# Cross attention on one core: probabilities transposed on VectorE in 32x32 blocks and put in place by transfers through HBM

**Trace summary.** How to read it: one execution, slowest core, us unless ns; L and a number is a source line. 1 busy time by engine, 2 the same in 40 slices (tenths; PEclk the granted TensorE clock), 3 DMA queues, 4 the chain that set the end, 5 groups by cost and what they waited for, 6 DMA issues and landing times. The chain is left out here.

```text
span 2264.9 us, 51063 instructions
## 1 busy us (share of the span) xinstructions
PE 2168.5 (96%) x21341; PEld 1793.5 (79%) x21344; DVE 906.1 (40%) x2303; ACT 946.2 (42%) x1716; POOL 783.1 (35%) x603
## 2 busy tenths in 40 slices
PE   7999999999999999999999999999999667699999
PEld 6788888888888888888888888888887436478887
DVE  4333333333333343333333333333334476544433
ACT  3344453435252635352526263535444333333322
POOL 4433433344333433443444244433432005022222
PEclk9999999999999999999999999999999876699999
DMA  4111112111110111012111110111110400022211
GB/s 159 39 38 56 36 41 66 31 43 49 48 52 22 49 48 54 22 47 61 40 35 46 51 50 25 54 44 48 38 36 13 178 0 2 23 89 98 93 65 47
DMA packets 70997, 115.39 MB, mean 51 GB/s; under 512 B 47184, under 2 KB 48848, under 8 KB 68464
## 3 DMA queue, kind: packets, MB, share of 16 engines
q1 hardware_dynamic: 69520, 109.98, 15.3%
q10 hardware_dynamic: 1248, 2.14, 0.3%
HBM read 103.69 MB, written 8.42 MB: 49 GB/s over the span
## 5 line engine op out<-in xcount | busy, mean ns | idle before, releaser
L458 ACT ACTIVATE b_kT<-b_kv,b_kb 128x366 f32<-128x366 f32 (+2 forms) x320 | 169.6, 530 | 656.9 <-PE b_kv L820 649.2
L818 PE MATMUL b_kv<-b_hi,w_hi 128*128 128x366 f32 (+2 forms) x1280 | 428.8, 335 | 15.0 <-DVE w_lo L676 15.0
L819 PE MATMUL b_kv<-b_lo,w_hi 128*128 128x366 f32 (+2 forms) x1280 | 399.7, 312 | 0.0
L820 PE MATMUL b_kv<-b_hi,w_lo 128*128 128x366 f32 (+2 forms) x1280 | 398.0, 311 | 0.0
L598 DVE COPY b_V<-b_kv 122x512 f32<-122x512 f32 (+2 forms) x208 | 143.7, 691 | 588.8 <-PE b_kv L842 413.5
L642 DVE CUSTOM_DVE_ANT_0 b_S<-b_s,b_rb 128x366 f32<-128x366 f32 (+2 forms) x640 | 276.3, 487 | 194.2 <-PE b_s L951 192.5
L840 PE MATMUL b_kv<-w_hi,b_hi 128*122 128x512 f32 (+2 forms) x832 | 353.7, 425 | 0.0
L842 PE MATMUL b_kv<-w_hi,b_lo 128*122 128x512 f32 (+2 forms) x832 | 329.0, 395 | 0.0
L841 PE MATMUL b_kv<-w_lo,b_hi 128*122 128x512 f32 (+2 forms) x832 | 328.8, 395 | 0.0
L818 PEld LDWEIGHTS b_kv<-b_hi,w_hi 128*128 128x128 f32 x1280 | 242.3, 189 | 63.2 <-issue 56.3
L488 ACT ACTIVATE b_S<-b_S,b_nm,b_rq 128x1344 f32<-128x1344 f32 (+1 forms) x256 | 267.8, 1050 | 1.1
(11 more groups left out here) (199 smaller groups left out, 3089.7 us busy)
## 6 DMA issues: line engine op xcount, KB each, us to landing
b_raw<-in_ctx_txt SPq DMA_DIRECT2D x48, 732.0 KB, 4.2
f_wraw<-in_w_up_gate SPq DMA_DIRECT2D x32, 512.0 KB, 3.8
b_raw<-in_ctx_img SPq DMA_DIRECT2D x16, 516.0 KB, 3.6
b_raw<-in_ctx_txt SPq DMA_DIRECT2D x16, 512.0 KB, 3.8
b_spare<-in_q_w SPq DMA_DIRECT2D x7, 1024.0 KB, 5.8
b_spare<-in_w_down SPq DMA_DIRECT2D x8, 512.0 KB, 5.3
wd_spill<-b_spare SPq DMA_DIRECT2D x8, 512.0 KB, 5.9
f_wdraw<-wd_spill SPq DMA_DIRECT2D x16, 256.0 KB, 2.8
```

Of the source, the lines that this page charges most:

```text
L458: nc.scalar.activation(kT[:, oc, 0:n], k_ps[:, 0:n], ACT.Identity, bias=bias).then_inc(k_done, 1)
L818: pe.matmul(out, w_hi[:, w, c, o], h[:, c, :], start=c == 0, stop=False)
L819: pe.matmul(out, w_hi[:, w, c, o], l[:, c, :], start=False, stop=False)
L820: last = pe.matmul(out, w_lo[:, w, c, o], h[:, c, :], start=False, stop=c == C - 1)
```

**Starting point.**

- Time, median of 3 (lowest to highest): 2269.61 us (2266.68 to 2270.49)
- Profiled execution: its time, its span: 2266.66 us, 2264.9 us
- Granted TensorE clock, mean: 0.972
- Busy, share of the span: PE, PEld: 96%, 79%
- Busy: DVE, ACT, POOL: 40%, 42%, 35%
- PE busy, 110 to 900 us: 790.00 of 790.00 us
- L976, the transposes of the probabilities: x1560, 233.7 us busy
- HBM traffic, mean: 49 GB/s

**Computes.**

```python
# x: (16, 64, 512); context: (16, 1601, 512); 16 heads of 32; all float32
def attention(q, k, v):
    scores = jnp.einsum('bqhd,bkhd->bhqk', q, k) * scale
    probs = jax.nn.softmax(scores, axis=-1)
    return jnp.einsum('bhqk,bkhd->bqhd', probs, v)
ctx_img = context[:, :257]
ctx_txt = context[:, 257:]                       # 1344 keys
q = rms_norm(linear(x, q_w, q_b), norm_q_w)
k = rms_norm(linear(ctx_txt, k_w, k_b), norm_k_w);  v = linear(ctx_txt, v_w, v_b)
k_img = rms_norm(linear(ctx_img, k_img_w, k_img_b), norm_k_img_w);  v_img = linear(ctx_img, v_img_w, v_img_b)
out = attention(q, k_img, v_img) + attention(q, k, v)
x = x + linear(out, o_w, o_b)                    # x is layernormed ahead of q
x = x + attn(layernorm(x));  x = x + ffn(layernorm(x))
```

**Change tried.** Nothing is changed in the last batch's way of transposing (TensorE), and nothing behind cross attention. For the other 15 batches:

- TensorE's transposes and the copies out of PSUM are gone. VectorE transposes each tile of 128 keys in place within 32x32 blocks; a transfer stores the tile in HBM and three or four transfers read it back so that the blocks stand where a full transpose has them. These stand in SyncE's queue between the loads.
- Text units are 384, 384, 384 and 192 keys, with no padding, so tiles are of 128 keys (the last text tile has 64, and image key 0 is its row 64). S is laid out in blocks of 32 keys.
- Weighing starts at the second unit of the next batch; V has 16 places in place of 13.
- There are three PSUM banks for keys and values (the bank of the transposes is free).
- One copy of the queries is kept: the two norm weights are now applied to the keys, as scale and bias of ScalarE's copy.
- Image key 0 has its own scores, exponential and sum.

```diff
-TU = 366
+TU = 384
-UNIT_COLS = (TU, TU, TU, 256, IMG + 1)
+UNIT_COLS = (TU, TU, TU, TXT - 3 * TU, IMG + 1)
+BANKS = 3
+TURNS = (((0, 1), (2,), (3, 4)), ((5, 6, 7), (), ()), ((8, 9, 10), (), ()), ((11, 12), (), ()), ((), (), ()))
+WEIGHED = (((), ()), ((0, 1, 2), (3,)), ((4, 5), (6,)), ((7, 8), (9,)), ((10,), (11, 12)))
+V_SLOTS = VT + 3
-        S = sb("b_S", [P, NP, KEYS])
-        q = sb("b_q", [P, Q_SLOTS, 2, C, L])
+        S = sb("b_S", [P, BLOCKS, NP, BK])
+        q = sb("b_q", [P, Q_SLOTS, C, L])
@@ SyncE
+                def put(b, t):
+                    n = blocks_of(t)
+                    sp.wait_ge(turn_done, VT * b + t + 1)
+                    sp.dma_start(keep["p_spill"][t, :, 0:n, :],
+                                 S[:, 4 * t:4 * t + n, :, :].rearrange("p k h n -> p k (h n)")).then_inc(p_out[t % 2], 16)
+                def get(b, t):
+                    sp.wait_ge(p_out[t % 2], stored(b, t))
...
+                    for c in range(blocks_of(t)):
+                        rows = 1 if t == SHARED and c == 2 else BK
+                        sp.dma_start(S[BK * c:BK * c + rows, 4 * t:4 * t + 4, :, :].rearrange("p k h n -> p k (h n)"),
+                                     keep["p_spill"][t].rearrange("(g k) c n -> c k g n", k=BK)[c, 0:rows]
+                                     ).then_inc(p_in[t % 3], 16)
                 def step(b, last=False):
+                    move(b - 1, (("w", 0), ("w", 1), ("r", 0), ("w", 2), ("r", 1)))
                     load(b, 2)
+                    move(b - 1, (("r", 2), ("w", 3), ("w", 4), ("r", 3), ("r", 4)))
...
                     load(b, 3)
...
@@ ScalarE
-                    nc.scalar.activation(kT[:, oc, 0:n], k_ps[:, 0:n], ACT.Identity, bias=bias).then_inc(k_done, 1)
+                    nc.scalar.activation(kT[:, oc, 0:n], k_ps[:, 0:n], ACT.Identity, bias=kbw[:, v, oc:oc + 1],
+                                         scale=wqk[:, v, oc:oc + 1]).then_inc(k_done, 1)
-                            if u and not first and oc % 2 and n0 + oc + 1 < NG:
-                                copy(b - 1, n0 + oc + 1)
@@ VectorE
+                def turn(b, t):
+                    if t < SHARED:
+                        dve.wait_ge(etxt_done, NP * (b + 1))
...
+                    tile = S[:, 4 * t:4 * t + blocks_of(t)].rearrange("p k h n -> p (k h n)")
+                    dve.transpose(tile, tile).then_inc(turn_done, 1)
                 def step(b, bb):
                     for u in range(UNITS):
                         previous(b, u, 0)
-                            copy(b - 1, n0 + 1)
+                            for t in TURNS[u][0]:
+                                turn(b - 1, t)
                         previous(b, u, 1)
+                            for t in TURNS[u][1]:
+                                turn(b - 1, t)
...
@@ TensorE
-                def turn(b, n):
-                    for i in range(4):
-                        last = pe.transpose(t_ps[0:m, i * P:(i + 1) * P], S[:, 4 * r + i, col:col + m], ident[:])
-                def weigh(b, parity, n):
+                def weigh(b, t):
+                    pe.wait_ge(p_in[t % 3], landed(b, t))
+                    for r in range(2):
+                        for jj in range(2):
+                            for i in range(4):
+                                head = 8 * r + 4 * jj + i
+                                last = pe.matmul(o_ps[HD * i:HD * i + HD, (2 * r + jj) * L:(2 * r + jj + 1) * L],
+                                                 V[0:real, v_slot(b, t), head * HD:(head + 1) * HD],
+                                                 S[0:real, 4 * t + 2 * jj:4 * t + 2 * jj + 2, 4 * r + i, :],
                 def step(b, bb):
                     for u in range(UNITS):
-                        opening(b, bb, u)
+                        if b:
+                            for t in WEIGHED[u][0]:
+                                weigh(b - 1, t)
                         previous(b, bb, u, 0)
                         for oc in range(C):
                             keys(b, bb, u, slot, oc)
-                            turn_behind(b - 1, u, oc)
```

More of the change, by code:

```diff
@@ L37 @@
 SHARED = FIRST_TILE[-1] - 1
-SHARED_ROW = UNIT_REAL[-2] // 2
-KEYS = TXT + IMG + 1
+SHARED_ROW = UNIT_REAL[-2] % P
+BK = 32
+TXT_BLOCKS = TXT // BK
+IMG_BLOCKS = (IMG - 1) // BK
+IMG_BLOCK = 4 * (VT - 2)
+BLOCKS = 4 * VT
 INTER = 2048
@@ L101, with place, blocks_of @@
 Q_SLOTS = 3
[L104 to L115, removed]
+PLACES = tuple((u, i) for u in range(UNITS) for i in range(C + UNIT_TILES[u]))
+BANKS = 3
+def place(u, i):
+    return sum(C + n for n in UNIT_TILES[:u]) + i
+def blocks_of(t):
+    return 3 if t == SHARED else 4
+TURNS = (((0, 1), (2,), (3, 4)), ((5, 6, 7), (), ()), ((8, 9, 10), (), ()), ((11, 12), (), ()), ((), (), ()))
+WEIGHED = (((), ()), ((0, 1, 2), (3,)), ((4, 5), (6,)), ((7, 8), (9,)), ((10,), (11, 12)))
+V_SLOTS = VT + 3
 LAST_ORDER = ([(t, r) for r in range(2) for t in range(6)] + [(t, r) for t in range(6, VT) for r in range(2)])
 LAST_SLOTS = 6
+LAST_GROUPS = len(LAST_ORDER)
 def last_engine(n):
@@ L129, in last_count, with v_slot, landed, stored @@
     return sum(last_engine(i) == last_engine(n) for i in range(n + 1))
-def bank_of(parity, u, i):
-    return (parity + sum(C + UNIT_TILES[v] for v in range(u)) + i) % 2
+def v_slot(b, t):
+    return (VT * b + t) % V_SLOTS
+def landed(b, t):
+    return sum(16 * blocks_of(v) for v in range(t % 3, VT, 3)) * b + sum(16 * blocks_of(v) for v in range(t % 3, t + 1, 3))
+def stored(b, t):
+    return 16 * (len(range(t % 2, VT, 2)) * b + t // 2 + 1)
 def build_cross(nc, io, keep):
@@ L196, in build_cross @@
         ratio = sb("b_ratio", [P, NP])
-        kv_ps = [ps("b_kv0"), ps("b_kv1")]
-        s_ps = [ps(f"b_s{i}") for i in range(4)]
-        t_ps, o_ps = ps("b_t"), ps("b_o")
+        s_one = sb("b_s_one", [P, NP])
+        e_one = sb("b_e_one", [P, 2, NP])
+        mx_img = sb("b_mx_img", [P, NP])
+        sums_end = sb("b_sums_end", [P, NP])
+        kv_ps = [ps(f"b_kv{i}") for i in range(BANKS)]
+        s_all = ctx.enter_context(nc.psum_tensor("b_s", [P, 4, 512], F32))
+        s_ps = [s_all[:, i, :] for i in range(4)]
+        o_ps = ps("b_o")
         n_ps, rs_ps = s_ps[3], s_ps[2]
-        last_ps = [t_ps, kv_ps[0], kv_ps[1], s_ps[0], s_ps[1], s_ps[3]]
+        last_ps = kv_ps + [s_ps[0], s_ps[1], s_ps[3]]
         x_ps, q_ps, rq_ps, lv_ps, had_ps = s_ps[1], s_ps[0], s_ps[1], s_ps[0], s_ps[0:2]
@@ L212, in build_cross @@
         rsum_done, ratio_done, pimg_done = sem("b_rsum_done"), sem("b_ratio_done"), sem("b_pimg_done")
-        pt_mm, pta_done, ptv_done = sem("b_pt_mm"), sem("b_pta_done"), sem("b_ptv_done")
+        turn_done, one_done, mx_done = sem("b_turn_done"), sem("b_one_done"), sem("b_mx_done")
+        arg_done, eone_done, sum_done = sem("b_arg_done"), sem("b_eone_done"), sem("b_sum_done")
+        p_out = [sem(f"b_p_out{i}") for i in range(2)]
+        p_in = [sem(f"b_p_in{i}") for i in range(3)]
         pv_mm, rs_mm, rs_done, oT_done = sem("b_pv_mm"), sem("b_rs_mm"), sem("b_rs_done"), sem("b_oT_done")
-        shared_in, pad_done = sem("b_shared_in"), sem("b_pad_done")
+        shared_in = sem("b_shared_in")
@@ L300, in step, with move @@
+                def move(b, what):
+                    if b >= 0:
+                        for way, t in what:
+                            (put if way == "w" else get)(b, t)
                 def step(b, last=False):
                     t = b // 2 + 1
+                    if b % 2 and t < NT:
+                        load_x(t)
+                    move(b - 1, (("w", 0), ("w", 1), ("r", 0), ("w", 2), ("r", 1)))
                     load(b, 2)
+                    move(b - 1, (("r", 2), ("w", 3), ("w", 4), ("r", 3), ("r", 4)))
@@ L485, in exp @@
                 def exp(b, v, p):
-                    cols = slice(0, TXT) if v == 0 else slice(TXT, TXT + IMG)
                     act.wait_ge(nm_done, 2 * b + v + 1)
-                    nc.scalar.activation(S[:, p, cols], S[:, p, cols], ACT.Exp, bias=nm[:, v, p:p + 1], scale=rq[:, 0, b:b + 1],
-                                         accum_out=sums[:, v, p:p + 1]).then_inc(eimg_done if v else etxt_done, 1)
[L491 to L496, removed]
+                    if b < B - 1:
+                        keys = S[:, 0:TXT_BLOCKS, p, :] if v == 0 else S[:, IMG_BLOCK:BLOCKS, p, :]
+                    elif v:
+                        keys = last_S[4][:, p, :]
+                    else:
+                        keys, end = last_text[:, :, p, :], last_S[3][:, p, 0:UNIT_REAL[3]]
+                        nc.scalar.activation(end, end, ACT.Exp, bias=nm[:, v, p:p + 1], scale=rq[:, 0, b:b + 1],
+                                             accum_out=sums_end[:, p:p + 1]).then_inc(etxt_done, 1)
@@ L498, in last_copy @@
+                    nc.scalar.activation(keys, keys, ACT.Exp, bias=nm[:, v, p:p + 1], scale=rq[:, 0, b:b + 1],
```

(125 more changed lines are left out.)

252 lines of the change are left out of this document (115 added, 137 removed).

**After the run.** Change in run time: -5.1%.

The changed kernel took 2151.82 us, median of 4 runs (2151.14 to 2156.13), against 2269.73 us before: a ratio of 0.9487, 95% interval 0.947 to 0.9503. That is 118 us less; the prediction had 162 us less. The time lies in the range that was given, 44 us above its middle.

A forecast was written before the change was run, and what follows sets the result against it. The prediction took TensorE to bound cross attention: 2269.6 us before, less 172 for the transposes, plus 10 for new waits, makes 2108 us, between 2085 and 2175 (faster 0.90, same 0.03, slower 0.07).

The forecast's parts named there:

- What bounds the kernel: Cross attention: TensorE, busy for all 109.0 us of a middle batch, sets the pace, so work taken off it shortens the time.
- The price of the transposes: Cross attention: 26 groups in each of 15 batches at 0.44 us a group, 11.4 us a batch, 172 us in all.
- The allowance for new waits: TensorE's stream after the change: 10 us added to the forecast for waits that the change might make.
- Fewer breaks in TensorE's stream: Cross attention: fewer breaks for weighing may give some microseconds; not counted in the sum.
- the mean share of the transfers, 0.55: DMA in cross attention: about 13.3 MB added a batch, some 137 GB/s, raises the share from 0.11 to near 0.55; fits.
- The two rivals: Two ways to lose the gain: 192-column matmuls, about 2260 us, and a chain at batch starts, about 2295; slower 0.07 overall.
- Float32r matmuls of 192 columns: Key projection: 768 such matmuls at 0.2 us more each give back 154 us, about 2260 us; no chance of its own.
- A chain of exponentials, in-order transposes and queue at each batch's start: TensorE waits 13 us for it, 15 times, about 2295 us; strongest way to slower, which had 0.07 overall.

**Why the prediction was right, and where 44 us of it were lost.**

**What bounds the kernel: right, and shown.** The prediction said that TensorE's stream sets the pace of cross attention, and that its transposes are what the change takes off. With as many transposes put back on TensorE and nothing else, their results unread, the kernel took 2270.46 us, 1.002 times the kernel before. So the gain of 118 us is the transposes of the probabilities leaving TensorE. The three banks, 16 value places, one query copy and 128-key tiles leave no net gain beside it: what they may give (about 15 us, untested) is used up by the waits and the lower clock that this run still had.

**The price of the transposes: 172 us, right in size.** It was read from the distance between starts, 0.44 us a group of four, and not from the 234 us of busy time. Put back, the transposes cost 118.6 us of time and took away 49.5 us of waits and lower clock, together 168. In the kernel before, the distances from a group of transposes to the next start sum to 10.9 us a batch (110 to 1530 us), near the 11.4 of the forecast; they are not all alike (0.35 us before a key or value tile, 0.53 before scores or weighing).

**The allowance for new waits: the step that failed.** 10 us had been allowed, with no row behind them. The trace shows 48.9 us of two waits, and a lower clock that comes to another 20 us. Per batch, 11.4 us were forecast to go and 7.3 went in the profiled executions: 3.3 us came back as waits (48.9 / 15) and 1.6 as clock (20.5 us in the 12.8 batches between 200 and 1500 us). That is 0.8 us too much, some 12 us in all. Fewer breaks in TensorE's stream, which the prediction named but put at nothing in its sum, may have given it; this remainder was not tested. That the time still fell within the range is owed to the range's width, not to the allowance.

**The first wait: what the transfers have to move, and less cover.** This is TensorE waiting for a tile of probabilities to come back from HBM before it multiplies it with the values ("weighing"). The prediction took the mean share of the transfers, 0.55, and said that it fits. The mean was 0.60 as measured, but the transfers come in bursts: in one, at a share of 1.0 and 250 to 263 GB/s, TensorE could go on only 7.4 us after a read-back was issued, where the median to landing is 3.2. With a quarter of the data in the same number of transfers (three quarters of each tile stayed unmoved, so the output is not the reference's) this wait went from 22.4 us to none and the kernel took 2125.67 us, 26 less. Bytes and packets went down together, so which of the two matters is open. Issuing the late tile ahead of a 768 KB load only made the next tile late (2151.12 us, no change). With the transposes put back on TensorE the wait was 10.0 us though the transfers were as full, so part of it is again lost cover.

**The second wait is GpSimd's sum of squares,** 26.5 us against 0.6 before. It stands before the norms, the small matmuls that add the squares of the keys over the partitions. Transposes and weighing had stood between keys and norms in the first unit, where neither stands now, and transposes in the image unit, so TensorE comes to the norms before GpSimd has added the squares. The prediction did not look at what the transposes had covered. That it is lost cover is shown by the transposes put back, with which this wait fell to 6.5 us. But it is not worth its 26 us by itself: with the sums moved ahead of GpSimd's split of the next context the kernel took 2160.06 us, 8 more, since 14 us came up before weighing and 13 at the small transposes that spread the reciprocal roots, which come from GpSimd too.

**The clock.** It was taken as 1.00 throughout. Spells near the half level came once TensorE had gaps, and with the transposes put back they nearly went (3.4 us in place of 20.5). But the loss did not follow the idle time in size: with the late tile issued first, 39.5 us of idle time went with 10.2 us of clock, and with a quarter of the data 21.0 us with 17.1. In the kernel before, runs of the same small matmuls started no spell. What starts one was not separated from the waits.

**The two rivals.** Float32r matmuls of 192 columns, feared for 0.2 us more each, start 0.11 us apart, where those of 256 had 0.12: no loss, and hardly a gain. A chain of exponentials, in-order transposes and queue at each batch's start, feared for 13 us a batch, cost 1.5 us a batch at most (22.4 / 15), and with little data to move nothing waited before weighing.

**What to carry to other kernels.**

Price work that leaves the bounding engine by the distance between starts, and then ask what it had covered: once the transposes no longer covered them, the next chains (sums on GpSimd, transfers, and the clock with them) took back 54 of 172 us here. A mean share of the transfers says little where they come in bursts; look for stretches near 1.0 and at who waits there. An idle time in the table is no gain in waiting: here 21 us taken off one wait came back at two others, and of the changes tried only taking away demand (moving a quarter of the data, which gives up the right output) made the kernel faster.

**What the runs showed of the hardware that was not expected.**

- A key matmul of 192 columns costs nearly what one of 256 did: starts 0.11 against 0.12 us apart, and a mean duration of 274 ns against 282 (here those of one batch of the changed kernel):

```profile
L919 PE MATMUL b_kv<-b_lo,w_hi 128*128 128x192 f32 x16 | 4.4, 274 | 0.0
```

- VectorE's transpose of 32x32 blocks took 1.2 us for 128x1024, in place, in float32. With transfers that keep 1 KB rows it made a full transpose that took no time of TensorE. The Trainium skill, "VectorE: DVE Perf Modes", section "The three transpose paths", calls the grid of 32x32 blocks "Useful for some layouts, useless for others"; here 13.3 MB of traffic a batch made it useful.
- Full transfer engines moved very different amounts: in the changed kernel's 451 stretches of 1 us between 110 and 1600 us with a share of 0.97 or more, the rate went from 154 to 449 GB/s.
- A transpose of 128x128 in float32 starts 0.11 us behind the one before it, while its mean duration in the rows is 0.27 (the transposes of the kernel before).
